# Softmax sums in batches on GpSimd, layer-norm sums on ScalarE accumulators

## The diff under test

- Softmax sums. `top` holds all 25 tiles of a group, 40 columns each, and `nmax` is made once per unit. POOL gathers the top scores minus the maximum of 13 tiles (slot 15) and of 12 tiles (slot 2 of the next step) into `topex`, 32 columns a tile; ACT takes one exponential over all of it (slot 2); POOL adds it up in five halving additions (slot 3). The 800 `extop` rows and their accumulator reads go. DVE's reciprocal moves from slot 2 to slot 4, `rtail` and `rwide` from slot 3 to slot 7.
- Norms. The copies of Hs and H1 become four rows each with an accumulator for the row sum. POOL subtracts the mean (`centre`, slots 11 and 19), ACT squares the centred rows with an accumulator and takes Ln and Exp (slots 11 and 19), POOL refines and scales (slots 13 and 21). DVE's statistics and aggregation and ACT's eight scalings go.
- OS times RI is written over OS. The scatter tables hotS move from slots 15, 16, 18, 20, 22, 24 and 0, 2 to 16, 17, 18 and 0, 1, 4, 5, 6.

```diff
-    HOT_SLOTS = (15, 16, 18, 20, 22, 24)
+    HOT_SLOTS = (16, 17, 18)
+    LATE_SLOTS = (0, 1, 4, 5, 6)
...
-        top = sb("top", [128, NB, 7 * 8])
+        top = sb("top", [128, T, TOP])
...
+            def centre(src, x, r, step, n):
+
+                pool.tensor_scalar(r[:, 1, :], r[:, 0, :], -1.0 / D, None, ALU.mult).then_inc(step, 1)
+                pool.wait_ge(step, 2 * n + 1)
+                pool.tensor_tensor(x[:, :, :], src[:, :, :], per_row(r[:, 1, :]), ALU.add).then_inc(step, 1)
...
+                pool.tensor_tensor(x[:, :, :], x[:, :, :], per_row(r[:, 4, :]), ALU.mult).then_inc(made, 1)
+
+            def gather(g, lo, hi, part):
+
+                pool.wait_ge(top_found[3], g * T + hi)
+                pool.wait_ge(nmax_made, g * T + hi)
+                pool.wait_ge(sum_step, 5 * g)
+                pool.tensor_tensor(topex[:, lo:hi, :], top[:, lo:hi, 0:32],
+                                   nmax[:, lo:hi].rearrange("p (t a) -> p t a", a=1).broadcast_to([128, hi - lo, 32]),
+                                   ALU.add).then_inc(gathered, 1)
+
+            def sum_tops(g):
+
+                pool.wait_ge(topex_made, g + 1)
+                for n, w in enumerate((16, 8, 4, 2, 1)):
+                    if n:
+                        pool.wait_ge(sum_step, 5 * g + n)
+                    pool.tensor_tensor(topex[:, :, 0:w], topex[:, :, 0:w], topex[:, :, w:2 * w], ALU.add) \
+                        .then_inc(sum_step, 1)
...
-            def layer_stats(src, ready, st, mvt, step, refined, n):
-                dve.wait_ge(ready, n + 1)
-                dve.wait_ge(refined, past(7 * n))
-                for r in range(R):
-                    dve.bn_stats(st[:, r, :], src[:, r, :]).then_inc(step, 1)
...
-                if t == 2 and s.runs(2):
+                if t == 4 and s.runs(2):
 
                     g = s.group(2)
-                    dve.wait_ge(sum_made, (g + 1) * T)
-                    dve.wait_ge(ri_done, past(g))
-                    dve.reciprocal(rinv[:, :], rsum[s.parity(2)][:, :]).then_inc(inv_made, 1)
...
+                    dve.wait_ge(sum_step, 5 * g + 5)
+                    dve.wait_ge(tail_inv_made, g)
+                    dve.wait_ge(rwide_made, g)
+                    dve.reciprocal(rinv[:, :], topex[:, :, 0]).then_inc(inv_made, 1)
...
+            def inv_std(x, r, step, squared, exped, n):
+
+                act.wait_ge(step, 2 * n + 2)
+                for j in range(R):
+                    ins = act.activation(squares[:, j, :], x[:, j, :], ACT.Square, accum_out=r[:, 2, j:j + 1])
+                ins.then_inc(squared, 1)
+                act.wait_ge(squared, n + 1)
+                act.activation(r[:, 0, :], r[:, 2, :], ACT.Ln, bias=eps_col[:, 0:1], scale=1.0 / D).then_inc(exped, 1)
                 act.wait_ge(exped, 2 * n + 1)
                 act.activation(r[:, 1, :], r[:, 0, :], ACT.Exp, scale=-0.5).then_inc(exped, 1)
...
-                    act.activation(H1[p][:, :, :], pO[0:LC, 0:R * D].rearrange("p (r d) -> p r d", r=R), ACT.Copy) \
-                       .then_inc(h1_copied, 1)
+                    for r in range(R):
+                        ins = act.activation(H1[p][:, r, :], pO[0:LC, r * D:r * D + D], ACT.Copy,
+                                             accum_out=rstd2[:, 0, r:r + 1])
+                    ins.then_inc(h1_copied, 1)
...
-                        act.activation(extop[:, :], top[:, o.buf, 0:KEEP], ACT.Exp, bias=nmax[:, o.buf:o.buf + 1],
-                                       accum_out=rsum[o.gpar][:, o.t:o.t + 1]).then_inc(sum_made, 1)
```

More of the change, by code:

```diff
@@ L519, in body @@
                                            .broadcast_to([D, G, H, TAILR]), ALU.mult).then_inc(tail_made, 1)
+                    if t == 15 and s.runs(1):
+                        gather(s.group(1), 0, FIRST, 0)
+                    if t == 2 and s.runs(2):
+                        gather(s.group(2), FIRST, T, 1)
                     if t == 3 and s.runs(2):
+                        sum_tops(s.group(2))
+                    if t == 7 and s.runs(2):
                         g = s.group(2)
@@ L559, in body @@
                                            .broadcast_to([G * NX, NX, CAP]), ALU.mult).then_inc(spread_made, 1)
-                    late = t in (0, 2)
+                    if t == 11 and s.runs(0):
+                        g = s.group(0)
+                        pool.wait_ge(h_copied, g + 1)
+                        pool.wait_ge(xnT_done, past(g))
+                        centre(Hs, xn, rstd, centred, g)
+                    late = t in LATE_SLOTS
                     if (late and s.runs(4)) or (t in HOT_SLOTS and s.runs(3)):
                         g = s.group(4 if late else 3)
-                        n = G * NSC - 2 + t // 2 if late else HOT_SLOTS.index(t)
+                        n = len(HOT_SLOTS) + LATE_SLOTS.index(t) if late else HOT_SLOTS.index(t)
                         i, c = divmod(n, NSC)
@@ L638, in found @@
                 src = pS[q.bank][:, q.cols] if r == 0 else left[:, q.buf, :]
-                dve.max(top[:, q.buf, 8 * r:8 * r + 8], src).then_inc(top_found[r], 1)
+                at = 8 * r if r < 3 else 30
+                dve.max(top[:, q.t, at:at + 8], src).then_inc(top_found[r], 1)
             def take(q, r):
@@ L647, in take @@
                 src = pS[q.bank][:, q.cols] if r == 0 else left[:, q.buf, :]
-                what = top[:, q.buf, 8 * r:8 * r + 8]
-                if r == 3:
-                    what = top[:, q.buf, 24:56].rearrange("p (a b) -> p a b", b=8)[:, :, 0:2]
+                what = top[:, q.t, 8 * r:8 * r + 8]
                 dve.match_replace(left[:, q.buf, :], what, src, TAKEN).then_inc(taken[r], 1)
-            def layer_stats(src, ready, st, mvt, step, refined, n):
-                dve.wait_ge(ready, n + 1)
-                dve.wait_ge(refined, past(7 * n))
-                for r in range(R):
-                    dve.bn_stats(st[:, r, :], src[:, r, :]).then_inc(step, 1)
[L660 to L664, removed]
             def between(s, t):
-                if t == 10 and s.runs(0):
-                    layer_moments(stats, mv, stat_step, s.group(0))
                 if t == 16 and s.k == 0:
@@ L772, in _ @@
             act.wait_ge(embedded, 1)
-            act.activation(Hs[:, :, :], pA[0:LC, 0:R * D].rearrange("p (r d) -> p r d", r=R), ACT.Copy) \
-               .then_inc(h_copied, 1)
+            for r in range(R):
+                ins = act.activation(Hs[:, r, :], pA[0:LC, r * D:r * D + D], ACT.Copy,
+                                     accum_out=rstd[:, 0, r:r + 1])
+            ins.then_inc(h_copied, 1)
             for n in range(QS, QS + 4):
@@ L835, in others @@
                        .then_inc(ri_copied, 1)
[L836 to L845, removed]
+                if t == 11 and s.runs(0):
+                    inv_std(xn, rstd, centred, squared, var_exp, s.group(0))
                 if t == 12 and s.runs(3):
@@ L931, in others @@
                     act.preload_act_table_set(EXP_LN_TABLES)
-                if t == 18 and s.runs(2):
-                    inv_std(mv2, rstd2, stat2_step, var2_exp, newton2, s.group(2))
+                if t == 19 and s.runs(2):
+                    inv_std(xn2[s.parity(2)], rstd2, centred2, squared2, var2_exp, s.group(2))
                 if t in (5, 7) and s.runs(4):
@@ L940, in others @@
                                    ACT.Copy).then_inc(xe_copied, 1)
[L941 to L947, removed]
                 if t == 8 and s.runs(4):
@@ L960, in others @@
                        .then_inc(xn2T_copied, 1)
+                if t == 2 and s.runs(2):
+                    g = s.group(2)
+                    act.wait_ge(gathered, 2 * g + 2)
+                    act.activation(topex[:, :, :], topex[:, :, :], ACT.Exp).then_inc(topex_made, 1)
                 if t == 2 and s.runs(3):
```

111 lines of the change are left out of this document (50 added, 61 removed).

## The program it belongs to

```python
h = tokens(x) ; h = concat(cls_tok, h)                 # [64, 198, 128]
n = layernorm(h)                                        # (x - mean) / sqrt(var + 1e-5)
Q, K, V = heads(n @ Wq.T + bq), heads(n @ Wk.T + bk), heads(n @ Wv.T + bv)   # 8 heads of 16
topv, top_idx = top_k(Q @ K.T / 4, 26)                  # per query row of 198
attn = zeros.at[top_idx].set(softmax(topv))
h = h + (attn @ V) @ Wo.T + bo
n = layernorm(h)
affinity = softmax(n @ gate_weight).T                   # [64, 16, 198]
gating, index = top_k(affinity, 24)
y = gelu(n[index] @ w1 + b1) @ w2 + b2
out = h + zeros.at[index].add(gating * y)
```

## The kernel as it stood

| what | value |
|---|---|
| time, median of 3 runs | 2276.37 us (2273.78 to 2276.7) |
| the profiled execution, its own time | 2275.48 us |
| its span, first to last instruction | 2273.5 us |
| DVE busy | 2109.5 us, 93% |
| PE busy | 1913.6 us, 84%, mean granted clock 0.901 |
| ACT busy | 1556.8 us, 68% |
| POOL busy | 958.6 us, 42% |

### Its profile

The page is one execution under the profiler, slowest core; times in us unless marked ns, Lnnn a source line. Parts: engine busy times, 40 slices in busy tenths (PEclk is TensorE's granted clock), DMA queues, the critical chain, the costliest instruction groups (busy, mean ns, idle before and its releaser), DMA issues. The chain is left out here.

```text
span 2273.5 us, 59764 instructions
## 1 busy us (share of the span) xinstructions
PE 1913.6 (84%) x13675; PEld 1559.9 (69%) x13675; DVE 2109.5 (93%) x10741; ACT 1556.8 (68%) x5484; POOL 958.6 (42%) x1731
## 2 busy tenths in 40 slices
PE   3677988888988898898888899888988898888888
PEld 2455776667776676777776677677766777666677
DVE  2899999999999999999999999999999999999920
ACT  2455777777677777777777777777777777777642
POOL 2233444444444444344444434444443444444331
PEclk8687999999999989999999989999899999999765
DMA  9544224444423344343234434332444433240000
GB/s 137 69 53 57 32 44 55 61 61 50 61 40 44 50 61 61 52 60 46 41 47 61 61 53 58 46 45 44 61 61 55 56 48 46 42 60 13 5 5 8
DMA packets 152748, 114.12 MB, mean 50 GB/s; under 512 B 13562, under 2 KB 148072, under 8 KB 152392
## 3 DMA queue, kind: packets, MB, share of 16 engines
q1 hardware_dynamic: 152392, 110.30, 36.4%
HBM read 90.98 MB, written 6.49 MB: 43 GB/s over the span
## 5 line engine op out<-in xcount | busy, mean ns | idle before, releaser
L652 DVE MATCH_REPLACE8 left<-top,left 128x198 f32<-128x198 f32 x2400 | 816.1, 347 | 4.6 <-issue 4.6
L578 POOL TENSOR_TENSOR prob<-left,ex 128x198 f32<-128x198 f32 x800 | 477.6, 610 | 631.3 <-DVE left L652 477.6
L639 DVE MAX8 top<-left 128x8 f32<-128x198 f32 x2400 | 740.7, 350 | 3.0 <-issue 2.2
L1302 PE MATMUL pT<-ident,prob 128*99 128x128 f32 x1600 | 361.6, 311 | 107.3 <-POOL prob L578 80.8
L988 ACT ACTIVATE ex<-pS,nmax 128x198 f32<-128x198 f32 x800 | 295.5, 422 | 180.7 <-DVE left L652 166.6
L1302 PEld LDWEIGHTS pT<-ident,prob 128*99 128x99 f32 x1600 | 234.9, 180 | 230.7 <-POOL prob L578 138.1
L981 ACT ACTIVATE nmax<-top 128x1 f32<-128x1 f32 x800 | 147.9, 199 | 309.8 <-DVE top L639 289.9
L569 POOL TENSOR_SCALAR hotS<-tok_iota,slotv 96x198 f32<-96x198 f32 x256 | 264.6, 1034 | 118.0 <-issue 96.3
L1015 PE MATMUL pA<-tokWT,X 126*99 126x128 f32 (+1 forms) x1280 | 284.8, 353 | 30.6 <-DMA X<-in_x_dram 30.6
L1015 PEld LDWEIGHTS pA<-tokWT,X 126*99 126x99 f32 (+1 forms) x1280 | 263.5, 280 | 31.5 <-DMA X<-in_x_dram 17.5
L996 ACT ACTIVATE extop<-top,nmax 128x26 f32<-128x26 f32 x800 | 253.1, 316 | 38.6 <-DVE top L639 0.2
(11 more groups left out here) (168 smaller groups left out, 3259.6 us busy)
## 6 DMA issues: line engine op xcount, KB each, us to landing
X<-in_x_dram SPq DMA_DIRECT2D x192, 150.1 KB
X<-in_x_dram SPq DMA_DIRECT2D x192, 149.3 KB
X<-in_x_dram SPq DMA_DIRECT2D x192, 148.5 KB
HR<-Hs SPq DMA_DIRECT2D x32, 198.0 KB
out_dram<-Y SPq DMA_DIRECT2D x32, 198.0 KB
QM<-QT SPq DMA_DIRECT2D x248, 24.8 KB, 1.9
PT<-in_L_tok_W_dram SPq DMA_DIRECT2D x1, 294.0 KB, 3.0
PT<-in_L_ffn_b_dram SPq DMA_DIRECT2D x6, 8.0 KB
```

The lines of the kernel that those rows point to most:

```text
L578: pool.tensor_tensor(prob[:, q.buf, :], left[:, q.buf, :], ex[:, q.buf, :], ALU.mult) \
L639: dve.max(top[:, q.buf, 8 * r:8 * r + 8], src).then_inc(top_found[r], 1)
L652: dve.match_replace(left[:, q.buf, :], what, src, TAKEN).then_inc(taken[r], 1)
L1302: ins = pe.transpose(pT[m.bank][0:LC, at:at + 128], prob[:, m.buf, LC * c:LC * c + LC], ident[:, :])
```

## Forecast, written ahead of the run

DVE was taken as the bound, full in 93% of the span. 2275.5 us - 65.7 off DVE + 17.4 for the late chain + 4 at the ends = 2231.2, stated as 2232; the forecast's own range 2216 to 2257.

## Timing with the edit

The edit saved 1.5% of the run time.

The changed kernel takes 2241.36 us, the median of four runs; the kernel before, beside it, took 2276.53. The ratio is 0.9846 with a 95% interval of 0.9832 to 0.986: 35 us faster, where 44 were forecast, inside the forecast's own range of 2216 to 2257. The profiled execution took 2245.35 us and has a span of 2243.5.

A forecast was written before the change was run, and what follows sets the result against it.

The forecast's parts named there:

- What comes off DVE: Norm statistics and aggregations leave DVE in the full middle stretch: 62 norms of 1.06 us, 65.7 us less.
- The prices of the new rows: Added work on ACT and POOL: copy row 0.26 us, square 0.39, wide centring operation 1.26, five additions 3.1.
- The second rival: The gain is eaten: accumulating ACT rows cost 0.51 us each, 2.1 us late a step, about 2276 us; chance 0.13.
- Place one: Softmax sum on POOL at the head of a step, before DVE's reciprocal: costs nothing, 1.4 us in hand.
- Place two: First norm's chain, slots 11 to 19: scores of tiles 19 to 22 late, 0.6 us a step, 17.4 us in 29 steps.
- the walk from prob of tile 11 to the broadcast of the routing table: Part of the first norm's chain on PE: transposes of tile 11, then the broadcast 1.98 us behind them, at 1152.7.
- the full gain: Rival: the first norm's chain stays inside DVE's time as PE keeps its higher level, 2215 us; chance 0.17.
- The ends: Set-up about 1 us more, behind the last tile 3 us (aff waiting for POOL's additions, H1): 4 us in all.
- The third rival: Slower: DVE waits at scores of tiles 19 to 22 longer than the norms took, 2285 to 2305 us; chance 0.15.
- The fourth rival: POOL's moved work holds DVE up at the memory port they share, about 140 us, about 2370 us; chance 0.03.

The follow-up runs named there:

- the first experiment: Changed kernel with, on ACT in slot 11, the copy of OS put ahead of the first norm's squares, Ln and Exp: 2217.5 us, ratio 0.9741 to the kernel before.
- fifth: Changed kernel with both norms put back as in the kernel before, keeping only the batched softmax sum and moved scatter tables: 2280.93 us, ratio 1.0012 to the kernel before.
- sixth: Changed kernel with DVE's reciprocal of the softmax sums half a unit earlier, behind tile 3 instead of tile 4: 2258.07 us, ratio 0.9906 to the kernel before.
- seven: Changed kernel with POOL's scatter tables back in the slots of the kernel before: 2245.33 us, ratio 0.9855 to the kernel before.

## Looking back

### Why the prediction was right, and where it was not

**What comes off DVE** was right to a few us. For the changed kernel, 2275.5 - 65.7 + (44.4 - 12.1) of gaps before the searches + 0.6 at the ends = 2242.7, and that execution took 2245.35. With the first experiment's order, which has the changed kernel's instructions, 2275.5 - 65.7 + (13.3 - 12.1) + 0.9 = 2211.9 against 2215.85. The 3 to 4 us between are not traced to single rows; DVE's busy time in the middle of the changed kernel fell by 2091.69 - 2030.27 = 61.4 us and not by 65.7, so its other work took a few us more.

**The prices of the new rows** came out lower than taken. An accumulating square holds ACT 0.31 us (1129.88 to 1130.19) where 0.39 was taken, a copy row of H 0.25 where 0.26 was; the wide operation of centring is 1.04 us on POOL instead of 1.26, the five additions 2.87 instead of 3.1. The second rival, the eaten gain with 0.51 us a row, fell with them: the read starts before its activation ends, as the earlier trace rows had shown.

**Place one** was right: at nothing, with 1.6 us in hand, shown by the fifth and sixth experiments.

**Place two** had the right chain and the wrong size and place. The prediction named the chain (OS behind the squares, OS times RI, prob of tiles 10 and 11) and TensorE's level as what decides, and put 0.6 us a step, 17.4 in all, on the scores of tiles 19 to 22. Measured were 32.3 us more than before, 1.1 a step, three quarters of it ahead of tile 17. The step that failed is the walk from prob of tile 11 to the broadcast of the routing table, "1.98 us behind them": that row was read where PE had its higher level, and the level was let vary only for the two pairs of products behind it. The walk itself gave the late OS and prob (prob of tile 10 6.7 us behind the spread's start, 1147.3 - 1140.6; measured 6.1); that PE's wait for them would change PE's level for the next 10 to 17 us was not in it. At the lower level PE, with 78% of the higher one's time in use (8.88 of 11.40 us), has more to do than time. Started 1.86 us late as well, it was late one unit earlier than the walk said; in step 3 of the first experiment the lower level without the late start made no gap. Where the level does not fall for long ahead of tile 17, the gaps are the predicted ones: 4.8 us in the first experiment, between the full gain's 0 and the forecast's 17.4.

**The ends** were priced too dear: 0.36 us at the set-up (first search at 53.02 instead of 52.66) and 0.26 at the tail, not 4. What hid the additions in front of aff I did not follow. This error and the one at place two have opposite signs, so the time came nearer by luck; without it the forecast would have been 2229.

**The third rival**, slower through this chain, named the right place to look at too high a price: a late step costs 1.5 to 3.1 us ahead of tile 17, near the 2.1 to 3.1 it said, but only 11 of the 28 steps counted are late.

**The fourth rival**, the port, fell. The searches take 350 and 346 ns on the mean with POOL at 54% of the span, 350 and 347 before with 42%. The Trainium skill, Perfetto Trace Analysis, section Optimizing Scalar/DVE Operations, warns that moving work between these two engines might not help, as they share a read port. This trace does not bear that out for these operations: in the first experiment's order 59 of the 65.7 us that left DVE came off the time.

### What to carry to other kernels

When work is moved from a full engine to slacker ones, look in their queues for the one copy that a third engine is waiting for and put it ahead of the new rows; here the order of two neighbours on ACT was worth 24 of 59 us. Walk a chain through TensorE at both levels wherever the walk itself gives it a new wait, for here the price of two such waits lay in what followed them, several tiles on. And try the order before the work: that move cost the norm's squares 0.05 us.

### What the hardware showed

Two short waits of PE were enough to go with a long loss of clock: 1.26 and 1.86 us, 3.4 us from the start behind one to the start behind the other, with PE busy 2.64 of 4.50 us [1130.50 to 1135.00 above], and then 13.6 us at 0.50. In the kernel before, waits of about 0.95 and 1.48 us lie 4.9 us apart in most steps, and in steps 4 to 31 no lower stretch there is over 6.8 us. Over the changed kernel and experiments six and seven, 32 of their 84 such steps have a stretch of 10 us or more there, 31 of them behind both waits in full, and every one of the 32 and no other has the gap at tile 17. But 13 steps had both waits and no long stretch. What tells these apart stays open; the waits are needed as a rule and not enough.

An accumulating activation is longer in its durations, 0.31 + 0.19 us, than in what it holds: the next one starts 0.31 us behind it (1129.88 to 1130.19), and only 0.09 us behind the start of the accumulator read (1130.10).
